# State additions directly behind the scan and reordered state transposes in a two-layer kernel, and a separate semaphore for the gate products of its expert stage

**Trace summary.** One profiled execution on the slowest core, in us unless ns is written; L12 is line 12 of the kernel. 1 busy time (PEld: TensorE's weight loads), 2 busy tenths in 40 slices (PEclk: granted clock), 3 DMA queues, 4 the chain that ended last, 5 costly groups with the idle time before them and its releaser, 6 DMA issues. The chain is left out here.

```text
span 828.6 us, 14020 instructions
## 1 busy us (share of the span) xinstructions
PE 711.4 (86%) x3870; PEld 577.9 (70%) x3871; DVE 598.9 (72%) x1441; ACT 440.6 (53%) x994; POOL 302.0 (36%) x464
## 2 busy tenths in 40 slices
PE   3899997999999979989998999996657877788675
PEld 2788886455555558878896888885445766667564
DVE  6389987455455458878896898888238778877786
ACT  2376665222222236556664666664485676676663
POOL 5111274010001044665664445223113244453444
PEclk9999999899999999999999999999867789798979
DMA  7253461111111031221111112000000000000001
GB/s 229 96 178 103 173 236 41 32 48 43 38 38 51 21 88 42 89 75 51 51 49 41 52 38 53 25 25 0 1 1 1 1 0 2 1 1 2 0 1 52
DMA packets 34970, 42.80 MB, mean 52 GB/s; under 512 B 4720, under 2 KB 31152, under 8 KB 33904
## 3 DMA queue, kind: packets, MB, share of 16 engines
q1 hardware_dynamic: 32336, 35.21, 13.5%
q0 software_dynamic: 2592, 7.08, 2.5%
HBM read 33.10 MB, written 9.18 MB: 51 GB/s over the span
## 5 line engine op out<-in xcount | busy, mean ns | idle before, releaser
L1249 ACT ACTIVATE sc<-sc,nmax 128x128 f32<-128x128 f32 (+3 forms) x128 | 71.5, 559 | 47.9 <-DVE nmax L1298 47.8
L802 PE MATMUL ps<-ew,xT 128*128 x184 | 86.9, 616 | 4.3 <-issue 2.4
L1878 DVE TENSOR_TENSOR_SCAN hs<-da,ps 128x512 f32<-128x512 f32 x64 | 75.2, 1205 | 19.4 <-PE ps L1636 16.6
L1650 PE MATMUL ps<-ident,hs 128*128 128x128 f32 x256 | 40.7, 303 | 43.8 <-DVE acc L1893 43.8
L1650 PEld LDWEIGHTS ps<-ident,hs 128*128 128x128 f32 x256 | 32.1, 155 | 49.4 <-issue 46.8
L1307 DVE TENSOR_SCALAR sc<-sc,rrec 128x128 f32<-128x128 f32 (+3 forms) x128 | 62.4, 488 | 4.5
L1242 ACT ACTIVATE pT_h<-ps 128x128 fp32r<-128x128 f32 (+3 forms) x128 | 55.0, 430 | 19.5 <-PE ps L1180 16.8
L1298 DVE CUSTOM_DVE_ANT_0 sc<-ps,index 128x128 f32<-128x128 f32 (+3 forms) x128 | 61.7, 484 | 4.8 <-PE ps L59 1.2
L802 PEld LDWEIGHTS ps<-ew,xT 128*128 128x128 f32 x184 | 33.9, 194 | 44.0 <-issue 44.0
L1312 DVE TENSOR_TENSOR pT_l<-ps,pT_h 128x128 fp32r<-128x128 f32 (+3 forms) x128 | 61.7, 484 | 3.3 <-ACT pT_h L1242 0.9
L589 DVE SCALAR_TENSOR_TENSOR index<-irelu,small,index 128x128 f32<-128x128 f32 (+3 forms) x128 | 63.3, 553 | 0.8 <-ACT irelu L565 0.2
(11 more groups left out here) (243 smaller groups left out, 2237.3 us busy)
## 6 DMA issues: line engine op xcount, KB each, us to landing
ew<-in_L_experts SPq DMA_DIRECT2D x8, 1536.0 KB
wq_raw<-in_L_attn_wq SPq DMA_DIRECT2D x32, 128.0 KB, 2.2
wo_raw<-in_L_attn_wo SPq DMA_DIRECT2D x32, 128.0 KB, 2.2
slots_scratch<-zero_row SPq DMA_DIRECT2D x1, 2944.0 KB, 10.8
xg<-slots_scratch SPq DMA_DIRECT2D x23, 128.0 KB, 2.0
y_scratch<-e_y POOLq DMA_DIRECT2D x22, 128.0 KB, 2.1
wq_raw<-in_L_attn_wq_idx SPq DMA_DIRECT2D x16, 128.0 KB, 2.3
xg<-in_L_mlp SPq DMA_DIRECT2D x8, 256.0 KB, 2.8
```

Source lines behind the costliest of these rows:

```text
L802: last = pe.matmul(ps[:, bank, :], xT[:, u, k, :], ewf[:, bass.ds(e * WE + (at + k * HE), HE)], start=k == 0, stop=k == KD - 1)
L1249: act.activation(pr[:, u, j, 0:width(j)], sc[:, u, j, 0:width(j)], ACT.Exp, bias=nmax[:, u, j:j + 1], scale=-1.0, accum_out=rowsum[:, u, j ...
L1650: last = pe.transpose(ps[:, HB + g, (2 * m + k) * P:(2 * m + k + 1) * P], hs[:, p % RH, k, (2 * g + m) * P:(2 * g + m + 1) * P], ident[:, :])
L1878: dve.tensor_tensor_scan(hs[:, p % RH, k, :], da[:, p % RD, k, :], ps[:, DB + k, :], 0.0, ALU.mult, ALU.add).then_inc(s_scan, 1)
```

**Timings so far.**

- time, median of 3: 828.28 us (827.49 to 832.68)
- profiled execution: time, span: 830.5 us, 828.6 us
- TensorE (PE) busy: 711.4 us, 86%
- VectorE (DVE) busy: 598.9 us, 72%
- ScalarE (ACT) busy: 440.6 us, 53%
- GpSimd (POOL) busy: 302.0 us, 36%
- mean granted TensorE clock: 0.937
- expert stage, hidden products: from 152.4 to 289.9 us
- last part, scans: from 627.0 to 819.9 us

**Task.**

```python
# layer 0: x = x + attention(xn) + experts(xn)
for e in range(E):                                   # 8 experts, top 2 per token
    g = silu(x @ w_gate[e]) * (x @ w_up[e])
    out = out + combine[:, e:e+1] * (g @ w_down[e])
# layer 1: x = x + scan(xn) + ffn(xn)
def step(h, inp):                                    # 512 steps, h is [batch, 256, 16]
    dt_t, Bp_t, C_t, x_t = inp
    h = exp(dt_t[..., None] * A) * h + (dt_t * x_t)[..., None] * Bp_t[:, None, :]
    return h, einsum('bdn,bn->bd', h, C_t)
...
h = silu(x @ w_gate) * (x @ w_up)                    # 256 -> 1024
h_sparse = _sparsify_2to4(h)                        # keeps the 2 largest magnitudes of every 4
ffn = h_sparse @ w_down
```

**Modification.** In the last part VectorE makes the addition of unit p-1 directly behind the scan of unit p, ahead of the feed-forward's work of that step. TensorE transposes the states into the second bank first and then into the first, each bank with a semaphore of its own, and both ahead of the gate, up and down(0) products of that step; the up products go from between the feeds to the end of the step, and the first half of `turn_hidden` goes between the feeds. ScalarE scales the inputs of unit p+2 ahead of the states of unit p-1. In the expert stage the gate products have a semaphore of their own, so SiLU waits for them alone; the order of a step becomes leave (down product), enter two blocks ahead, middle (hidden transposes), expand the next block.

```diff
@@ -719,15 +720,19 @@
             def blocks(eng, enter, expand, leave, middle):
 
 
-                def step(n, u, first=False, last=False):
-                    if not last:
-                        enter(n + 1, 1 - u)
-                    expand(n, u)
+                def step(n, u, first=False):
                     if not first:
                         leave(n - 1, 1 - u)
+                    more = not isinstance(n, int) or n + 2 < BLOCKS
+                    if more:
+                        enter(n + 2, u)
                     middle(n, u)
+                    if not isinstance(n, int) or n + 1 < BLOCKS:
+                        expand(n + 1, 1 - u)
 
                 enter(0, 0)
+                enter(1, 1)
+                expand(0, 0)
                 step(0, 0, first=True)
                 for r in range(1, UN):
                     step(r, r % 2)
@@ -735,7 +740,7 @@
                     for r in range(UN):
                         step(i * UN + r, r % 2)
                 for n in range(UN * (GROUPS - 1), BLOCKS):
-                    step(n, n % 2, last=n == BLOCKS - 1)
+                    step(n, n % 2)
                 leave(BLOCKS - 1, (BLOCKS - 1) % 2)
 
             def nothing(n, u):
@@ -782,7 +787,7 @@
                 @block.tensor
                 def _(pe):
                     pe.sem_inc(xt_ps, 2)
-                    pe.sem_inc(gu_ps, 2)
+                    pe.sem_inc(u_ps, 2)
                     pe.sem_inc(y_ps, 2)
 
                     def enter(n, u):
@@ -797,12 +802,12 @@
                         e = pe.value_load(block_expert[0:1, bass.ds(n, 1)], min_val=0, max_val=NE - 1)
                         pe.wait_ge(xt_cp, n + 2)
                         pe.wait_ge(s_hid, n + 1)
-                        for bank, at in ((2 * u, G0), (2 * u + 1, U0)):
+                        for bank, at, done in ((2 * u, G0, g_ps), (2 * u + 1, U0, u_ps)):
                             for k in range(KD):
                                 last = pe.matmul(ps[:, bank, :], xT[:, u, k, :],
                                                  ewf[:, bass.ds(e * WE + (at + k * HE), HE)],
                                                  start=k == 0, stop=k == KD - 1)
-                        last.then_inc(gu_ps, 1)
+                            last.then_inc(done, 1)
 
                     def leave(n, u):
                         e = pe.value_load(block_expert[0:1, bass.ds(n, 1)], min_val=0, max_val=NE - 1)
@@ -831,12 +836,12 @@
 
                     def enter(n, u):
                         act.wait_ge(xt_ps, n + 3)
-                        act.wait_ge(gu_ps, n + 1)
+                        act.wait_ge(u_ps, n + 1)
                         act.activation(xT[:, u, :, :], ps[:, 4, 0:D].rearrange("p (k t) -> p k t", k=KD),
                                        ACT.Copy).then_inc(xt_cp, 1)
 
                     def expand(n, u):
-                        act.wait_ge(gu_ps, n + 3)
+                        act.wait_ge(g_ps, n + 1)
                         act.activation(gate[:, u, :], ps[:, 2 * u, :], ACT.Silu).then_inc(s_silu, 1)
 
                     def middle(n, u):
@@ -854,6 +859,7 @@
 
                     def expand(n, u):
                         dve.wait_ge(s_silu, n + 1)
+                        dve.wait_ge(u_ps, n + 3)
                         dve.tensor_tensor(hid[:, u, :], gate[:, u, :], ps[:, 2 * u + 1, :],
                                           ALU.mult).then_inc(s_hid, 1)
 
@@ -1433,7 +1439,7 @@
             xbt_pool = sem("z_xbt_pool")
             d_ps = sem("z_d_ps")
             s_scan = sem("z_scan")
-            h_ps = sem("z_h_ps")
+            h_ps = [sem("z_h_ps0"), sem("z_h_ps1")]
             y_add = sem("z_y_add")
             hc_ready = sem("z_hc")
             y_pool = sem("z_y_pool")
@@ -1650,7 +1656,7 @@
                                 last = pe.transpose(ps[:, HB + g, (2 * m + k) * P:(2 * m + k + 1) * P],
                                                     hs[:, p % RH, k, (2 * g + m) * P:(2 * g + m + 1) * P],
                                                     ident[:, :])
-                        last.then_inc(h_ps, 1)
+                        last.then_inc(h_ps[g], 1)
 
                     turn_rows(0)
                     project(0)
@@ -1676,24 +1682,22 @@
                         t, r = p // NW, p % NW
                         if p + 1 < NU:
                             feed(p + 1, 0)
+                        if r == 0:
+                            turn_hidden(t, 0)
                         if r == 1:
                             turn_hidden(t, 1)
-                            if t + 2 < NT:
-                                up(t + 2, 0)
                         if r == 3:
                             down(t, 1)
                         if p + 1 < NU:
                             feed(p + 1, 1)
-                        if r == 3 and t + 2 < NT:
-                            up(t + 2, 1)
+                        turn_state(p, 1)
                         turn_state(p, 0)
                         if r == 2:
                             down(t, 0)
-                        turn_state(p, 1)
-                        if r == 0:
-                            turn_hidden(t, 0)
                         if r % 2 == 0 and t + 2 < NT:
                             gate(t + 2, r // 2)
+                        if r % 2 == 1 and t + 2 < NT:
+                            up(t + 2, r // 2)
 
                 @block.scalar
                 def _(act):
@@ -1755,7 +1759,7 @@
                     def scale_state(p):
 
                         n, b = UNITS[p]
-                        act.wait_ge(h_ps, 2 * p + 2)
+                        act.wait_ge(h_ps[1], p + 1)
                         if p >= RC:
                             act.wait_ge(y_pool, p - RC + 1)
                         for m in range(2):
@@ -1819,10 +1823,10 @@
                                 magnitude(1, 0)
                         if r == 2 and t + 2 < NT:
                             silu(t + 2, 0)
+                        if p + 2 < NU:
+                            scale_inputs(p + 2)
                         if p > 0:
                             scale_state(p - 1)
-                        if p + 2 < NU:
-                            scale_inputs(p + 2)
                         if r == 1:
                             if t + 1 < NT:
                                 magnitude(t + 1, 1)
@@ -1882,12 +1886,12 @@
                     def add_state(p):
 
                         n, b = UNITS[p]
-                        dve.wait_ge(h_ps, 2 * p + 1)
+                        dve.wait_ge(h_ps[0], p + 1)
                         dve.wait_ge(s_skip, 3 * b + 3)
                         if p > 0:
                             dve.wait_ge(y_add, 2 * p)
-                        if (p + 1) // NW > 0:
-                            dve.wait_ge(acc_add, (p + 1) // NW)
+                        if p // NW > 0:
+                            dve.wait_ge(acc_add, p // NW)
                         for m in range(2):
                             j = b * TB + m
                             dve.scalar_tensor_tensor(acc[:, j, :], ps[:, HB, m * D:(m + 1) * D],
@@ -1970,11 +1974,15 @@
                     for p in range(NU):
                         t, r = p // NW, p % NW
                         scan(p)
+                        if p > 0:
+                            add_state(p - 1)
+                            if p - 1 == last_of(0):
+                                close(0, 0)
                         if r == 0:
                             if t + 1 < NT:
                                 product(t + 1, 1)
                             if t > 0:
-                                residual(t - 1, 2 * (p - 1))
+                                residual(t - 1, 2 * p)
                         if r == 2 and t + 2 < NT:
                             product(t + 2, 0)
                         if t + 1 < NT:
@@ -1984,10 +1992,6 @@
                                 count(t + 1)
                             if r == 3:
                                 keep(t + 1)
-                        if p > 0:
-                            add_state(p - 1)
-                            if p - 1 == last_of(0):
-                                close(0, 0)
                     residual(NT - 1, 2 * (NU - 1))
                     add_state(NU - 1)
                     close(1, 0)
```

More of the change, by code:

```diff
@@ L700, in two_layers @@
             xt_cp = sem("e_xt_cp")
-            gu_ps = sem("e_gu_ps")
+            g_ps = sem("e_g_ps")
+            u_ps = sem("e_u_ps")
             s_silu = sem("e_silu")
```

**Estimate beforehand.** The prediction took no engine as full in the last part before, VectorE as setting the pace after, and TensorE as full in the expert stage: 828.3 - 18 (last part) - 1 (expert stage) = 809 us, range 801 to 821.

**Effect.** Faster: a run takes 6.3% less time than it did.

The change takes the kernel from 827.88 to 775.91 us (medians of four), a ratio of 0.9365 with a 95% interval of 0.9337 to 0.9392: 52 us less, where 19 were forecast. The profiled execution's span is 773.8 us (828.6 before), the mean granted TensorE clock 0.963 (0.937).

What follows compares the result with a forecast made beforehand.

Steps and rivals of the forecast that it cites:

- the ring: Last part: TensorE stands 41.4 us before state transposes for VectorE's late addition, so feeds and the next scans come late.
- VectorE would set the pace: Last part, after the change: VectorE bounds it at about 20 us of work a tile, against about 25.7 before.
- about 1 us a unit: Last part: TensorE's wait for the addition shrinks to this from up to the whole feed-forward work.
- no feed would stand behind an up product: Last part, TensorE's queue: feeds no longer wait behind up products; about 13 of 16.5 us of feed waits go.
- VectorE's 35 us of waits: Last part: waits of 16.5, 2.6, 8.6 and 7.4 us; about 13 and 5 were to go, -18 us.
- ScalarE was thought to stay nearly as full as VectorE: Last part: with its table loads ScalarE stays nearly full, so only 5 of the 16 us behind it go.
- the expert stage was called full: Expert stage: TensorE full, waiting 1.4 us in 142 and 3.9; earlier SiLU worth 0 to 2 us, taken as 1.
- The rival: Last part: second bank's transposes wait for ScalarE's scaling, 0.5 us lost on 32 units, 844 us; chance of slower 0.03.

**Why the prediction was wrong: right ring, both gains sized from the waits instead of the work.**

**The outcome.** The kernel became 52 us faster, 827.9 to 775.9, outside the forecast of 809 us (801 to 821). Two causes add up. Moving VectorE's state addition directly behind the scan, and nothing else, took the kernel before from 830.6 to 789.3 us, 41 less; the new expert stage alone took it to 820.0, 11 less.

**What held: the ring.** The prediction said that TensorE's state transposes wait for an addition which VectorE makes too late, that TensorE's queue then feeds the next scans late, and that VectorE would set the pace once this is gone, at about 20 us of work a tile. The runs show it. With the addition's move alone, the time from the first scan to the last fell from 192.9 to 150.6 us, the same as with the full change (150.8). After the change VectorE is busy for 24.96 of 25 us in the middle of the part. TensorE's wait for the addition is 0.2 us in all, where about 1 us a unit was forecast; its largest wait is now 19.3 us in front of the feeds, for the scans, and so for VectorE. Shorter waits also came with a higher granted clock of TensorE: 0.86 on average over the last part before, 0.97 after, and 0.97 with the addition's move alone. How much of the 42 us came by way of the clock no run separates. One detail did not hold: the forecast said that no feed would stand behind an up product, but in the new order the up products end a step and the next step's first feed follows them. It cost nothing that shows, as the scans wait 0.6 us for their feeds.

**What failed first: only 18 of VectorE's 35 us of waits were taken to go.** Between 640 and 810 us of the kernel before, VectorE waited 16.5 us for feeds, 2.6 for a scan's other input from ScalarE, 8.6 for SiLU and 7.4 for the magnitudes. The sum took 13 of the 16.5 us and only 5 of the last 16, those behind ScalarE, because ScalarE was thought to stay nearly as full as VectorE. Two things were wrong in it. The 35 us were not those of the whole part, where VectorE stood idle for 41.7 of 196 us. And ScalarE's lateness was part of the same ring. In the kernel before it was itself waiting for the state transposes (waits from 640 to 810 us: total, times, longest):

```profile
ACT xg L1763 <- PE ps L1650: 40.2, 13, 4.5
...
ACT wq_raw L1763 <- PE ps L1650: 9.0, 7, 2.0
```

These are 49.2 us in 170. With the addition's move alone, and ScalarE's order as before, they fell to 23.6 us in the whole part (18.6 with the full change), and no wait of VectorE for SiLU was left. ScalarE did stay nearly as full as VectorE, 22.97 of 25 us, but after the change VectorE waits for it nowhere in the last part's loop: being full did not make it late. The bound that follows from "VectorE sets the pace" was in the trace: VectorE had 154.3 us of work in the 196.0 us of the part, so 41.7 us to gain. The part became 42.6 us shorter (153.4): 38.6 us of idle time went, and VectorE's busy time fell by another 4.0, for which no run shows the reason. The prediction's own figures said much the same, about 20 us of work in 25.7 a tile, which over eight tiles is about 46 us to gain. It named the pacemaker and then did not use its work as the sum.

**What failed second: the expert stage was called full, worth 0 to 2 us.** TensorE waited there only 1.4 us for the hidden product and 3.9 in front of the expert products, so the prediction took 1 us. The stage gave 10.1 us between the first and the last hidden product. Between those two TensorE was busy for 132.8 of 137.5 us (the window of the kernel before: us; PE, PEld, DVE, ACT, POOL busy; PE clock; DMA share, GB/s):

```profile
152.40:289.90 137.50, 132.81 (x479) 80.02 (x480) 70.60 (x146) 32.08 (x65) 12.02 (x23) 1.00 0.12 39
```

That reads as 3% idle, while a step was 6.25 us long and could be 5.79, which is 7%. The Trainium skill, "Perfetto Trace Analysis", section "Identifying the Most-Contended Engine", says that the busy share of matmuls is not a good measure of how close a kernel is to its roofline. This trace agrees that it misleads, by those two numbers. The Trainium skill's reason, that pipelined matmuls look smaller in a trace, points the other way from what is seen here, where the busy column hid lost time. Starts show what it hides. A step of the kernel before (down product L812, hidden product on VectorE, hidden transposes L821, row transposes L792, gate products L802), then one after (L817, hidden product, L797, L826, L807):

```profile
207.50 1.89 PE L812 MATMUL ps<-ew,e_hT 128*128 x8
...
208.33 0.69 DVE L857 TENSOR_TENSOR e_hid<-e_gate,ps 128x512 f32<-128x512 f32 x1 [1.64 <-ACT e_gate L840]
...
209.23 0.60 PE L821 MATMUL ps<-ident,e_hid 128*128 128x128 f32 x4
...
209.66 0.38 PE L792 MATMUL ps<-ident,xg 128*128 128x128 f32 x2
...
210.19 1.12 PE L802 MATMUL ps<-ew,xT 128*128 x2
```

```profile
202.72 1.89 PE L817 MATMUL ps<-ew,e_hT 128*128 x8
...
202.91 0.69 DVE L863 TENSOR_TENSOR e_hid<-e_gate,ps 128x512 f32<-128x512 f32 x1 [0.42 <-PE ps L807]
...
204.44 0.38 PE L797 MATMUL ps<-ident,xg 128*128 128x128 f32 x2
...
204.66 0.60 PE L826 MATMUL ps<-ident,e_hid 128*128 128x128 f32 x4
...
205.10 3.60 PE L807 MATMUL ps<-ew,xT 128*128 x8
```

Before, two row transposes (L792) start at 209.66 and the gate products only at 210.19, 0.53 us later. After, the same two transposes take 204.66 - 204.44 = 0.22 us, and the four hidden transposes behind them 205.10 - 204.66 = 0.44, with no gap in front of the gate products. The hidden product starts 0.83 us behind the down product's start before and 0.19 after. Between the wait for it and the gate products TensorE's queue has to read the block's expert number and make an address. In both steps the trace has that read right behind the end of the hidden product: from 209.3 us before (the product ends at 208.33 + 0.69 = 209.02), from 203.8 after (203.60). Before, the down product is nearly through by then, and the gate products start only once the read is done and the address is made; after, the read ends at 204.1, ahead of the row and hidden transposes. With that reading left out of the kernel before, order and semaphores unchanged, a step took 5.81 us. So TensorE's queue, not its array, was late: it was held by the wait for the hidden product and had too little array work in hand to hide the reading. In the changed kernel with SiLU again behind the up products a step took 6.08 us: 0.29 of the 0.46 us are the gate products' own semaphore, measured in this direction only. The other 0.17 come with the new order; how the order gives them no run shows.

**The parts of the change that the last part did not need.** TensorE's new order puts no time on the result when the addition is early: with the old order put back in the changed kernel it took 777.7 us (775.9 with the new order, with overlapping intervals), and 150.3 us from first to last scan. With the addition put back late in the changed kernel, so with the new orders of TensorE and ScalarE, the last part was 171.6 us long against 192.9 in the old orders: the new orders together recover half of what the late addition costs. They and the early addition are cures for one wait, and their gains do not add. ScalarE's new order (inputs ahead of states) was not undone alone; the addition's move reached the full gain with ScalarE's order as before.

**The rival.** The prediction's way to a slower kernel, with 0.5 us lost at each unit because the second bank now waits for ScalarE, did not occur: TensorE's waits at its state transposes come to 0.7 us in the last part, none of them for ScalarE.

**What to carry to other kernels.**

When engines hold each other up in a ring and one edit opens it, size the gain by the busy time of the engine that then sets the pace over the whole stretch, not by a share of each wait: waits on a second engine can be the same ring seen from another side, as ScalarE's were here. Put the instruction that frees a single buffer directly behind the one that makes it possible, ahead of work that nobody waits for, before reordering the engine that waits. For a matmul stage that looks full, compare the step's length with the distances of starts, and see which register reads stand behind a wait in the queue.

**What the runs showed of the hardware.**

Not expected: with VectorE without idle time, GpSimd's subtraction of 128x1024 elements became longer, from a median of 2.36 us to 3.48, though its shortest is unchanged (first the kernel before, then after):

```profile
L1522 POOL TENSOR_TENSOR kT_l<-xn,kT_h x8: 2352/2360/2377, 636.7 to 814.5; 128x1024 fp32r<-128x1024 f32 x8
```

```profile
L1528 POOL TENSOR_TENSOR kT_l<-xn,kT_h x8: 2350/3479/3489, 625.6 to 761.0; 128x1024 fp32r<-128x1024 f32 x8
```

One of them, with VectorE beside it, in the changed kernel:

```profile
701.66 1.88 DVE L1915 TENSOR_TENSOR index<-f_mag 128x768 bf16<-128x768 f32 x3
...
702.28 3.49 POOL L1528 TENSOR_TENSOR kT_l<-xn,kT_h 128x1024 fp32r<-128x1024 f32 x1 [1.80 <-ACT xn L1789]
...
703.47 2.31 DVE L1882 TENSOR_TENSOR_SCAN hs<-da,ps 128x512 f32<-128x512 f32 x2
```

VectorE's comparisons (three instructions, two inputs from SBUF each) end at 703.54 us. GpSimd's subtraction, recorded from 702.28, ends at 705.77, which is 2.36 us, its undisturbed length, behind 703.41, within 0.13 us of the comparisons' end. Of the eight subtractions after the change, the six that are recorded from 0.60 to 0.67 us after the start of such comparisons took 3.43 to 3.49 us; the other two, one at the very end of comparisons and one away from them, and all eight of the kernel before, where the comparisons were over, took 2.35 to 2.38. The Trainium skill, "SBUF — State Buffer", section "SBUF: two separate sides", says that VectorE operations with two SBUF inputs and GpSimd operations that read SBUF share a pair of ports, as an exclusive lock held for the whole instruction. These rows agree, as they read like a start held back rather than a slower rate. GpSimd has room for it: it is busy for 93.7 of 153.4 us in this part.

TensorE's reading of one expert number took 0.30 us in its queue, two a block. It is in no busy column, and with the addresses made from it it cost 0.44 us a block (6.25 against 5.81 without it) where a late wait stood in front.
